# VectorE's copy of a block's result moved behind scan, product and join in a two-layer kernel of state-space scan, attention and experts

**Profile.** How to read it: one execution, slowest core, us unless ns; L and a number is a source line. 1 busy time by engine, 2 the same in 40 slices (tenths; PEclk the granted TensorE clock), 3 DMA queues, 4 the chain that set the end, 5 groups by cost and what they waited for, 6 DMA issues and landing times. The chain is left out here.

```text
span 805.5 us, 15671 instructions
## 1 busy us (share of the span) xinstructions
PE 585.2 (73%) x4512; PEld 425.7 (53%) x4512; DVE 683.7 (85%) x1263; ACT 455.9 (57%) x825; POOL 478.4 (59%) x504
## 2 busy tenths in 40 slices
PE   3575036668989998999999803903599999999960
PEld 2343012226666656666677503802488888888750
DVE  6886699989998988889887778797999999999907
ACT  1768279838776677749573145840355445554525
POOL 2453067866878787888878500244566776777530
PEclk9755559999999999999999955555699999999985
DMA  8431332344545535543544170120111111111119
GB/s 234 166 92 57 119 84 88 117 124 120 133 132 134 137 114 137 128 136 111 143 122 120 57 209 0 44 62 1 36 44 40 51 48 44 46 47 49 41 46 283
DMA packets 69212, 78.41 MB, mean 97 GB/s; under 512 B 10896, under 2 KB 44150, under 8 KB 69136
## 3 DMA queue, kind: packets, MB, share of 16 engines
q1 hardware_dynamic: 54320, 57.32, 25.4%
q0 software_dynamic: 9216, 17.85, 8.0%
q10 hardware_dynamic: 5600, 2.24, 1.0%
HBM read 62.43 MB, written 15.99 MB: 97 GB/s over the span
## 5 line engine op out<-in xcount | busy, mean ns | idle before, releaser
L512 POOL DMA_INDIRECT results<-res,pair_of x144 | 147.4, 1024 | 66.6 <-issue 37.5
L506 POOL DMA_INDIRECT xrow<-rows,row_of x144 | 143.4, 996 | 44.8 <-issue 26.2
L664 ACT ACTIVATE arena<-ph 128x512 f32<-128x512 f32 x144 | 86.3, 599 | 111.6 <-PE ph L903 110.9
L917 PE MATMUL po<-w2f,arena 128*128 x864 | 123.0, 285 | 0.0
L872 PE MATMUL pb<-work,idf 128*128 128x512 f32 x214 | 114.3, 625 | 2.7 <-DVE work L1314 2.3
L901 PE MATMUL ph<-xrT,w1h 128*128 128x128 f16 x576 | 112.9, 222 | 0.1
L1295 DVE TENSOR_TENSOR_SCAN work<-decay,pb 128x512 f32<-128x512 f32 x86 | 104.1, 1210 | 9.8 <-PE pb L872 9.7
L903 PE MATMUL ph<-xrT,w1l 128*128 128x128 f16 x576 | 112.1, 220 | 0.0
L902 PE MATMUL ph<-xrT,w1h 128*128 128x128 f16 x576 | 111.9, 220 | 0.0
L917 PEld LDWEIGHTS po<-w2f,arena 128*128 128x128 f32 x864 | 104.7, 191 | 2.4 <-issue 0.4
L848 PE MATMUL pb<-parts,pick 128*128 128x512 bf16 x128 | 50.8, 400 | 52.4 <-DVE work L1295 30.0
(11 more groups left out here) (222 smaller groups left out, 1317.9 us busy)
## 6 DMA issues: line engine op xcount, KB each, us to landing
work<-c_rows SPq DMA_DIRECT2D x64, 256.0 KB, 3.6
c_ring<-c_rows SPq DMA_DIRECT2D x64, 256.0 KB, 3.5
decay<-in_w SPq DMA_DIRECT2D x16, 256.0 KB, 3.4
w2f<-in_w SPq DMA_DIRECT2D x8, 512.0 KB, 6.9
rows<-rows SPq DMA_DIRECT2D x16, 256.0 KB, 2.2
decay<-results SPq DMA_DIRECT2D x16, 256.0 KB, 3.9
big<-results SPq DMA_DIRECT2D x16, 256.0 KB, 4.8
xrow<-rows,row_of POOLq DMA_INDIRECT x144, 3.1
```

The source lines that it names most:

```text
L506: e.indirect_dma_start(xrow[:, b % XR, :], None, rows_dram[l], bass.IndirectOffsetOnAxis(row_of[:, b:b + 1], 0)).then_inc(s_row[b % XR], 16)
L512: e.indirect_dma_start(res_dram[l], bass.IndirectOffsetOnAxis(pair_of[:, b:b + 1], 0), res[:, b % RR, :], None, bounds_check=NRES - 1, oob ...
L664: e.activation(hid_f[:, b % FR, :], ph[:, b % 2, :], ACT.Gelu).then_inc(s_gelu, 1)
L917: ins = e.matmul(o, hid_f[:, b % FR, c * P:(c + 1) * P], w2f[:, bass.ds(en * HID + (l * NE * HID + c * D), D)], start=False, stop=(c == HC ...
```

**Old kernel.**

- time, median of 3: 806.77 us (806.3 to 808.74)
- profiled execution: 807.24 us, span 805.5 us
- PE busy: 585.2 us (73%)
- DVE (VectorE) busy: 683.7 us (85%)
- ACT (ScalarE) busy: 455.9 us (57%)
- POOL (GpSimd) busy: 478.4 us (59%)

**Reference program.**

```python
x = L0_attn_x                                  # (16, 256, 128)
xn = _layernorm(x)
x = x + scan_part(xn) + top2_of_8_experts(xn)  # first layer
xn = _layernorm(x)
x = x + attention(xn) + x_and_experts(xn)      # second layer

def scan_part(x):                              # N = 16 states
    delta = softplus((x @ W_dt) @ W_dtproj + b_dtproj)
    A_bar = exp(delta[..., None] * A)          # A = -exp(A_log)
    Bx = (delta * x)[..., None] * B_sel[:, :, None, :]
    h = associative_scan(h[t] = A_bar[t] * h[t-1] + Bx[t])
    return sum(C_sel[:, :, None, :] * h, axis=-1) + D_param * x

# experts: softmax gate, the best 2 of 8; h = gelu(xt @ w1 + b1), 128 -> 512;
# out = h @ w2 + b2, 512 -> 128; sum of the two, weighted
```

**Modification.** In the loop over a group's steps the call that makes VectorE's copy of a block's result moves from between drive and scan to behind scan, product and join. Nothing else is changed.

```diff
                 for n in range(NS):
                     if n + 1 < NS:
                         drive(g, n + 1)
-                    if (tick := tick_at(g, n)) is not None:
-                        blocks_tick(0, tick)
                     scan(g, n)
                     if not alone(g * NS + n):
                         weigh(g, n)
                     if follows(g * NS + n):
                         join(g * NS + n)
+                    if (tick := tick_at(g, n)) is not None:
+                        blocks_tick(0, tick)
```

**Effect.** The kernel now needs 1.7% less time.

The changed kernel takes 793.26 us (792.4 to 794.52, 8 runs) against 806.5 us (805.38 to 808.74, 8 runs): a ratio of 0.9832, 95% interval 0.9819 to 0.9845, 13.2 us less. The profiled execution took 793.73 us, with a span of 792.0 us. Nearly all of it comes out of the stage in which the experts' blocks run beside the scans. From the start of the first scan group to the start of the last operation of the scan part (L1318 to L1330) it was 464.9 - 108.4 = 356.5 us before and is 451.0 - 107.5 = 343.5 us after, 13.0 us less; the spans of the two profiled executions differ by 13.5 us.

A forecast was written before the change was run, and what follows sets the result against it. No single engine was taken to set the pace: VectorE and TensorE wait for each other. TensorE's waits for join and scan, 12.6 us in 180, gave a 19 us ceiling; some 40%, 7 us, gave 799.5 us, range 793.5 to 806.

The forecast's parts named there:

- where the time lay: From 187 to 457 us, VectorE's copy waits 13.7 us for TensorE's second product; nearly all should vanish with the scan first.
- part is given back: In place of the copy's wait, VectorE will sooner wait for spread rows, as TensorE has only 13.2 us idle to give.
- the share that gets through: Of a ceiling of 19 us over the 270 us, some 40%, 7 us, is gained, since TensorE's step stays nearly full.
- The rival: TensorE's second product waits 0.3 to 0.6 us for the previous block's later copy; 818 us; chance of slower 0.09.

**Why the prediction had the direction and missed the size.**

**The main cause.** The change made the kernel faster by 13.2 us, from 806.5 to 793.26 us, because VectorE no longer stands in front of a scan for TensorE's second product of an expert block, whose result it is to copy. That wait came to 20.8 us in 31 waits before and 3.5 us in 8 waits after. Two runs show that it is this wait and not the copy's own time. With the copy left in its new place but the wait for the product put back ahead of the scan, the kernel took 824.98 us. With VectorE's old order kept, and TensorE's second product made ahead of its first product of a later block, the wait fell to 7.9 us and the kernel took 798.32 us.

**Right: where the time lay.** The prediction said that no single engine sets the pace and that VectorE and TensorE idle for one another, that the copy's wait is at most one scan long (1.2 us each), and that a scan ahead of it would fill nearly all of it. It fell from 20.8 to 3.5 us, and with the copy directly behind the scan to 6.4 us.

**Right in kind: part is given back.** It said that VectorE would then sooner wait for TensorE's spread rows of B. It does, but only 1.1 us of it: most of what came back, 5.3 us, are waits of the scan for TensorE's sum over the states, which the prediction did not name. Of 17.3 us won, 6.4 went this way; a shorter wait at the end of the scan part returned 1.8.

**Wrong: the share that gets through.** The forecast was a gain of 7 us and 799.5 us, with 793.5 us as the lowest likely time; the measured time lies just below. The prediction took TensorE's idle time, 13.2 us in 180 us, as the room there was, scaled TensorE's waits for scan and join to 19 us over the stretch with expert blocks (the rows of that whole stretch have 16.3), and let 40% of that through "since TensorE's step stays nearly full". The term that failed is this 40%: 13.2 of 19 us came through, 70%. TensorE's step was not full in the sense that was meant. Over the first layer's scan part, which went from 356.5 to 343.5 us, its idle time fell by 7.8 us, and its busy time by 5.2 us, from 302.9 to 297.7, with 2,227 matmuls in both: a part of what the profile counts as busy went away with no work removed, and the sum had put that at nothing. Nor did added work on TensorE cost its full length. When 72 more products, which occupy TensorE for about 15.8 us, were added to the changed kernel, the time rose by 5.1 us, a third; about 14 us of added work on VectorE raised it by 8.4 to 9.6 us, some two thirds. So neither engine paces this part alone, and by this measure VectorE weighs about twice as much. A sum on VectorE's waits would have come nearer: 20.8 us that mostly vanish, less what comes back behind them, though that part (6.4 us here) would have had to be estimated.

On how to read such a profile the Trainium skill (Perfetto Trace Analysis, "Optimization Strategies") says that the goal is to keep the matmul engine as busy as possible, and that where it idles for other engines those are to be improved. This case's trace agrees as far as the share goes: with fewer waits of VectorE, TensorE's busy share of the first layer's scan part went from 302.9 / 356.5 = 85% to 297.7 / 343.5 = 87%, though its busy time fell.

**The rival came true and cost little.** The strongest way to a slower kernel was that TensorE's next product would wait 0.3 to 0.6 us for the later copy. That wait did appear: 1.2 us before, 10.7 us in 18 waits after, 0.6 us each. It took the place of waits for scan and join, which fell from 16.3 to 4.7 us, and so did not turn the result. With the copy right behind the scan, ahead of product and join, it is 5.2 us and the kernel takes 789.79 us, 3.5 us less; how much of that is due to this shorter wait is not shown. A part of the bank for each block, so that the product needn't wait for the copy, wasn't tried, since VectorE would read the bank while TensorE writes it; the Trainium skill (PSUM — Partial Sum Buffer, "PSUM bank collisions raise a hardware error") says that two engines may not use one bank and quadrant (32 partitions) at once, and no run here shows it.

**What to carry to other kernels.**

On an engine that works in order, put what may wait for another engine behind work that is ready and that others need, and only as far behind as covers the wait: here one scan of 1.2 us brought waits of up to 1.2 us from 20.8 to 6.4 us in all, and going on past product and join brought them to 3.5 us but made the kernel 3.5 us slower. Don't take an engine that shows as 93% busy (166.8 of 180 us of the kernel before) for the one that paces a stage: compare what added work costs on each, and count that work from its start to the next one's start, as records overlap (here a third of it on TensorE, about two thirds on VectorE). When two engines wait for each other in turns, price a change by the waits of the one where added work costs more, and subtract what comes back as new waits behind them.

**What the runs showed that was not expected.**

- TensorE's busy time is no count of its work: 5.2 us of 302.9 us vanished with the same 2,227 matmuls, and a product whose record lasts 0.38 us held up the next one for 0.22 us.
- A wait put in front of work that the other engine needs grew by feedback. With the wait ahead of the scan and the copy behind scan, product and join, the waits for the product rose to 36.2 us, not to the 20.8 us of the kernel before, TensorE's wait for the copy to 21.1 us, and the kernel took 18.5 us more than before.
- A small operation of VectorE fitted into the gap between a scan and the product that reads its result. With VectorE's copy there instead of behind product and join, idle time ahead of those products went from 3.7 to 1.3 us.
